# The last block of stage two in another order, in a two-layer transformer kernel

### Which function is being tuned?

```python
xn = _layernorm(x)
q = (x @ W_q.T).reshape(b, s, N_HEADS, HEAD_DIM).transpose(0, 2, 1, 3)
c_kv = x @ W_dkv.T
k = (c_kv @ W_uk.T).reshape(...)
v = (c_kv @ W_uv.T).reshape(...)
scores = jnp.einsum('bhqd,bhkd->bhqk', q, k)
scores = jnp.where(causal, -jnp.inf, scores)
attn = jax.nn.softmax(scores / np.sqrt(HEAD_DIM), axis=-1)
ctx = jnp.einsum('bhqk,bhkd->bhqd', attn, v)
...
g = jnp.einsum('th,ih->ti', xf, gate_w) * gate_s
u = jnp.einsum('th,ih->ti', xf, up_w) * up_s
hdn = jax.nn.silu(g) * u
out = jnp.einsum('ti,hi->th', hdn, down_w) * down_s
...
x = x + attention(xn) + feed_forward(xn)
```

### Which lines change?

The constants EARLY and AHEAD go up by one. The last block of stage two gets a list of its own: the latent projection c stands right after the second query projection, four maxima stand ahead of each gated product, and four more behind the last. The two down products of that block become four steps dn of one tile each, with their additions da as steps of their own; two maxima stand ahead of each addition and two behind it, and the first four scores stand ahead of the first and behind the second piece. The fourth stack (step 3) is loaded with the first three, and stacks 4 and 5 later, among the first scores. The wait of what reuses stage two's memory now names the new steps.

```diff
--- before.py
+++ after.py
@@ -51,9 +51,10 @@
 RIGHT = "right"
 LEAD = 16
 LAG = 3
+RING = ("mx", "mt", "ct", "fa", "fb", "dn")
 CT_LATER = 2
-EARLY = 3
-AHEAD = 2
+EARLY = 4
+AHEAD = 3
 STAGED = 16 * 6
 NSTK = 6
 QUARTERS = 4
@@ -119,6 +120,10 @@
     plan = [("xb2", 0), ("xT", 0, 0), ("w2", 0), ("xT", 0, 1), ("w2", 1), ("w2", 2), ("w2", 3), ("w2s",), ("w2p", 5), ("w2", 4)]
     for b in range(NB):
         nxt = chain(b + 1) if b + 1 < NB else dict.fromkeys(chain(0), [])
+        if b == NB - 1:
+            plan += [("q", b, 0), ("f1", b, 0), ("q", b, 1), ("st", b, 0), ("c", b), ("f1", b, 1), ("f1", b, 2), ("v", b, 0),
+                     ("f1", b, 3), ("k", b, 0), ("f1", b, 4), ("k", b, 1), ("st", b, 1), ("f1", b, 5), ("v", b, 1)]
+            break
         plan += [("q", b, 0)] + nxt["qT"]
         if b == 0:
             plan += [("w2d",), ("w2", 6), ("w2p", 7)]
@@ -128,8 +133,8 @@
         plan += [("st", b, 1)] + nxt["oT'"] + [("f1", b, 5)] + nxt["wo"] + nxt["wo'"] + [("v", b, 1)]
         if b == NB - 2:
             plan += [("ld", *s) for s in STEPS[:EARLY]]
-        plan += [("d1", b, 0)]
-        plan += nxt["xT"] + [("d1", b, 1)] + nxt["xT'"]
+        if b < NB - 1:
+            plan += [("d1", b, 0)] + nxt["xT"] + [("d1", b, 1)] + nxt["xT'"]
     return plan
 
 
@@ -170,7 +175,7 @@
     maxima, ends, begins, turn = [], [], [], []
     for n, s in enumerate(steps):
         begins.append(len(maxima))
-        if n < NSTK:
+        if n < EARLY:
             maxima.append(("ld", *s))
         for u, unit in enumerate((i, c, e) for i in range(TPB) for c in range(s[0] + 1) for e in range(2)):
             maxima.append(("mx", *s, *unit))
@@ -200,7 +205,7 @@
         count = TPB * (s[0] + 1)
         for kt in range(count):
             goal = min(len(maxima), max(goals.pop(0), ends[n] + LEAD))
-            loaded = n + NSTK - (n > 0)
+            loaded = n + NSTK - 1 if n else EARLY + kt // TPB
             if loaded < len(steps):
 
                 goal = min(goal, begins[loaded])
@@ -212,6 +217,8 @@
             plan.append(("sxd" if kt >= TPB * s[0] else "sx", *s, kt))
             if kt == count - 1 and n > 0 and n - 1 + NSTK < len(steps):
                 plan.append(("ld", *steps[n - 1 + NSTK]))
+            elif n == 0 and kt in (TPB - 1, 2 * TPB - 1):
+                plan.append(("ld", *steps[EARLY + kt // TPB]))
             units(goal)
             products.append(("pv", *s, kt))
             if kt % 2 and len(products) > LAG:
@@ -243,32 +250,26 @@
 
 
     plan2, plan3 = stage2_plan(), stage3_plan()
-    loads = [("ld", *s) for s in STEPS[:NSTK]]
+    loads = [("ld", *s) for s in STEPS[:EARLY]]
     first = [s for s in plan3 if s[0] in ("sx", "sxd")][:TPB]
     plan3 = [s for s in plan3 if s not in loads + first]
     cut = plan3.index(("mx", *STEPS[AHEAD], 0, 0, 0))
     head = [s for s in plan3[:cut] if s[0] in ("mx", "mr", "mt")]
-    plan3 = [s for s in plan3 if s not in head]
     b = NB - 1
 
     def take(n):
         return [head.pop(0) for _ in range(min(n, len(head)))]
 
 
-    hooks = [("q", b, 1), ("f1", b, 0), ("f1", b, 1), ("f1", b, 2), ("c", b), ("v", b, 0), ("f1", b, 3), ("k", b, 0),
-             ("f1", b, 4), ("k", b, 1), ("f1", b, 5), ("v", b, 1)]
     plan = []
     for s in plan2:
-        if s == ("d1", b, 0):
-            plan += first[:2]
-        if s == ("d1", b, 1):
-            plan += first[2:]
+        if s[:2] == ("f1", b):
+            plan += take(4)
         plan.append(s)
-        if s in hooks:
-            plan += take(3)
-        if s == ("v", b, 1):
-            plan += take(len(head))
-    return stage1_plan() + plan + loads[EARLY:] + plan3
+    plan += take(4) + first[:2]
+    for i in range(TPB):
+        plan += [("dn", b, i)] + take(2) + [("da", b, i)] + take(2) + first[2:] * (i == 1)
+    return stage1_plan() + plan + [s for s in plan3 if s not in plan]
 
 
 SIGNALS3 = {
@@ -276,6 +277,8 @@
     "mx": [("mx_done", 1), ("mx_red", 1)],
     "mr": [("m_all", 1)],
     "mt": [("m_turned", 1), ("m_neg", 1)],
+    "dn": [("down2_done", 1)],
+    "da": [("ffn_added", 1)],
     "sx": [("s_done", 1), ("p_exp", 1)],
     "sxd": [("s_done", 1), ("p_exp", 1), ("p_masked", 1)],
     "pv": [("pv_done", 1)],
@@ -379,7 +382,7 @@
         s12.close()
         early = ExitStack()
         ks01 = sb("ks01", [P, 2, T], F32R, early, RIGHT)
-        qs02 = sb("qs02", [P, 3, BLK], F32R, early, RIGHT)
+        qs_early = sb("qs_early", [P, 4, BLK], F32R, early, RIGHT)
         cmask = sb("cmask", [P, BLK], F32, early, RIGHT)
         junk = sb("junk", [P, 2, BLK], BF16, early, RIGHT)
         mT = sb("mT", [2 * TPB, 2, P], F32R, early, RIGHT)
@@ -388,7 +391,7 @@
 
         pr = sb("pr", [P, 4, 2, BLK], F32, early, RIGHT)
         ks_late = sb("ks_late", [P, 4, T], F32R, s23)
-        qs_late = sb("qs_late", [P, 3, BLK], F32R, s23)
+        qs_late = sb("qs_late", [P, 2, BLK], F32R, s23)
 
         ks = [ks_late[:, i, :] for i in range(4)] + [ks01[:, 0, :], ks01[:, 1, :]]
 
@@ -397,7 +400,7 @@
             n = TURN[j, p]
             return ks[(n - QUARTERS) % NSTK] if n >= QUARTERS else ks01[:, n % 2, tiles(n // 2, 2 * BLK)]
 
-        qs = [qs02[:, i] for i in range(3)] + [qs_late[:, i] for i in range(3)]
+        qs = [qs_early[:, i] for i in range(4)] + [qs_late[:, i] for i in range(2)]
         cxT = sb("cxT", [P, 2, 2 * P], F32, s23)
         rden = sb("rden", [P, 2, 2, 4], F32, s23)
         cx = sb("cx", [P, 2, TPB, D], F32, s23)
@@ -442,8 +445,8 @@
                 wait(eng, name, last(kinds))
 
         def stage2_over(eng):
-            for name, kinds in (("nat_done", "d1"), ("nat_free", "d1"), ("col_lo", "k"), ("T2_hi", "xT"), ("T2_lo", "xT"),
-                                ("h2_hi", "f1"), ("h2_lo", "f1"), ("o_gate", "out")):
+            for name, kinds in (("nat_done", "v"), ("nat_free", "v"), ("col_lo", "k"), ("T2_lo", "xT"),
+                                ("h2_lo", "f1"), ("down2_done", "dn"), ("o_gate", "out")):
                 wait(eng, name, last(kinds))
             for which in range(2):
                 eng.wait_ge(S[f"staged{NB - 1}{which}"], STAGED)
@@ -486,7 +489,8 @@
 
         bank_free = {"T": "T_lo", "qT": "T2_lo", "oT": "T2_lo", "xT": "T2_lo", "proj": "z_done", "down": "res_done",
                      "out": "nat_free", "wo": "nat_free", "v": "nat_free", "d1": "nat_free",
-                     "mx": "mx_red", "mt": "m_neg", "ct": "cx_norm", "fa": "fin_lo", "fb": "fin_sum"}
+                     "mx": "mx_red", "mt": "m_neg", "ct": "cx_norm", "fa": "fin_lo", "fb": "fin_sum",
+                     "dn": "ffn_added"}
 
 
         banks_of, before_in_bank = {}, {}
@@ -513,7 +517,8 @@
         def wait_bank(pe, step):
 
             for user in before_in_bank[step]:
-                wait(pe, bank_free[user[0]], user)
+                done = ("da", *user[1:]) if user[0] == "dn" else user
+                wait(pe, bank_free[user[0]], done)
 
         block = ctx.enter_context(nc.Block())
 
@@ -572,7 +577,7 @@
                         wait(sp, "T2_done", ("qT", NB - 1, 1))
                         wait(sp, "o_gate", last("out"))
                         sp.dma_start(cmask[:], A["causal"]).then_inc(S["cmask_in"], 16)
-                    if s == 3:
+                    if s == EARLY:
                         stage2_over(sp)
                     if s >= NSTK:
                         jj, pp = STEPS[s - NSTK]
@@ -735,6 +740,12 @@
                     product(pe, gu[f % 2][:, 1, :], lambda a, k: wu1[:, a, k, tiles(m)], rhs, KD)\
                         .then_inc(S["gu2_done"], 1)
 
+                elif kind == "dn":
+                    _, b, i = step
+                    wait(pe, "h2_lo", ("f1", b, M1 - 1))
+                    wait_bank(pe, step)
+                    product(pe, bank_of(step)[:, 0:D], lambda a, m: hT2[:, a, m, tiles(i)], lambda a, m: wd1[:, a, m, :], M1)\
+                        .then_inc(S["down2_done"], 1)
                 elif kind == "mx":
                     _, j, p, i, c, e = step
                     slot = TURN[j, p] % NSTK
@@ -1167,6 +1178,13 @@
                     dve.scalar_tensor_tensor(hr2[:, f % 2, :], gu[f % 2][:, 1, :], gus1[:, m:m + 1], tg2[:, f % 2, :],
                                              ALU.mult, ALU.mult).then_inc(S["h2_raw"], 1)
 
+                elif kind == "da":
+                    _, b, i = step
+                    n = TPB * b + i
+                    wait(dve, "down2_done", ("dn", b, i))
+                    wait(dve, "xb2_done", ("xb2", b))
+                    dve.tensor_tensor(x[:, n, :], bank_of(("dn", b, i))[:, 0:D], x[:, n, :], ALU.add)\
+                        .then_inc(S["ffn_added"], 1)
                 elif kind == "mx":
                     _, j, p, i, c, e = step
                     units = at["mx_done", step] - 1
@@ -1220,6 +1238,8 @@
                     _, j, i = step
                     n = TPB * FINISH.index(j) + i
                     wait(dve, "fin_done", step)
```

(2 more changed lines are left out.)

### Where does the old version spend its time?

One profiled execution on the slowest core, in us unless ns is written; L12 is line 12 of the kernel. 1 busy time (PEld: TensorE's weight loads), 2 busy tenths in 40 slices (PEclk: granted clock), 3 DMA queues, 4 the chain that ended last, 5 costly groups with the idle time before them and its releaser, 6 DMA issues. The chain is left out here.

```text
span 987.1 us, 17014 instructions
## 1 busy us (share of the span) xinstructions
PE 857.9 (87%) x5944; PEld 577.2 (58%) x5944; DVE 662.7 (67%) x1574; ACT 428.6 (43%) x624; POOL 236.6 (24%) x279
## 2 busy tenths in 40 slices
PE   4689989898858989887898899999998999999997
PEld 3578788687836878764644444544444544444445
DVE  5653846647577575746356786788887788888823
ACT  3331322323033232312235553567665566666773
POOL 3742734525144232411101110010100110101011
PEclk9799999999859999998758995999999999999998
DMA  9000000000131121240121221121101211121001
GB/s 309 1 0 2 0 2 0 1 1 1 45 105 65 64 78 60 91 146 31 64 76 48 67 66 33 56 66 43 59 17 43 67 35 54 42 83 34 18 2 43
DMA packets 26241, 49.81 MB, mean 50 GB/s; under 512 B 3312, under 2 KB 12272, under 8 KB 25376
## 3 DMA queue, kind: packets, MB, share of 16 engines
q1 hardware_dynamic: 26160, 48.72, 15.5%
HBM read 33.77 MB, written 14.81 MB: 49 GB/s over the span
## 5 line engine op out<-in xcount | busy, mean ns | idle before, releaser
L1181 DVE TENSOR_REDUCE mxp<-bank 128x1 f32<-128x512 f32 x384 | 243.7, 684 | 48.1 <-PE bank L745 46.9
L931 ACT ACTIVATE pr<-pairA 128x1024 f32<-128x1024 f32 (+1 forms) x160 | 150.5, 941 | 154.7 <-PE pairA L765 153.0
L785 PE MATMUL bank<-pr,vv 128*32 128x256 f32 (+1 forms) x2304 | 174.6, 392 | 0.9 <-ACT cxT L941 0.9
L1323 POOL TENSOR_SCALAR_AFFINE_SELECT pr<-pr 128x256 f32<-128x256 f32 x128 | 51.2, 408 | 440.3 <-ACT pr L931 440.0
L931 ACT ACTIVATE pr<-pairB 128x1024 f32<-128x1024 f32 (+2 forms) x160 | 136.2, 851 | 13.8 <-PE pairB L765 12.7
L1186 DVE CUSTOM_DVE_ANT_0 junk<-bank,cmask 128x128 bf16<-128x128 f32 (+3 forms) x256 | 116.6, 486 | 22.8 <-PE bank L745 22.3
L785 PEld LDWEIGHTS bank<-pr,vv 128*32 128x32 f32 x2304 | 68.0, 113 | 66.9 <-issue 30.9
L745 PE MATMUL bank<-ks_late,qs_late 48*128 48x512 f32 (+2 forms) x200 | 70.7, 416 | 11.0 <-DVE mxp L1181 6.8
L745 PE MATMUL bank<-ks_late,qs 48*128 48x512 f32 (+3 forms) x176 | 61.4, 405 | 10.1 <-DVE mxp L1181 6.4
L1280 POOL TENSOR_TENSOR hT<-hr,hT 128x512 fp32r<-128x512 f32 x36 | 46.4, 1291 | 95.8 <-ACT hT L852 95.8
L745 PE MATMUL bank<-ks,qs 48*128 48x512 f32 (+3 forms) x160 | 57.5, 442 | 13.1 <-DVE mxp L1181 7.2
(11 more groups left out here) (168 smaller groups left out, 1494.3 us busy)
## 6 DMA issues: line engine op xcount, KB each, us to landing
scr_q<-qks SPq DMA_DIRECT2D x24, 256.0 KB
scr_k<-qks SPq DMA_DIRECT2D x24, 256.0 KB
ks_late<-scr_k SPq DMA_DIRECT2D x10, 392.0 KB
qs<-scr_q SPq DMA_DIRECT2D x34, 96.0 KB
qs_late<-scr_q SPq DMA_DIRECT2D x30, 96.0 KB
ks<-scr_k SPq DMA_DIRECT2D x8, 294.0 KB
ks_late<-scr_k SPq DMA_DIRECT2D x8, 294.0 KB
ks<-scr_k SPq DMA_DIRECT2D x6, 392.0 KB
```

Of the source, the lines that this page charges most:

```text
L785: mm = pe.matmul(bank[0][32 * c:32 * c + 32, lo - hf * 2 * P:2 * P], vv[:, kt, 2 * p + e, :], pr[:, g % 4, e, lo:(hf + 1) * 2 * P], start= ...
L931: act.activation(pr[:, g % 4, :, off:], gu[g % 2][:, :, off:], ACT.Exp, scale=QK_SCALE)\
L1181: dve.tensor_reduce(to, scores[:], AX_X, ALU.max).then_inc(S["mx_red"], 1)
L1323: pool.affine_select(out=square, in_=square, compare_op=ALU.is_ge, fill=0.0, base=0, pattern=[[0, 2], [1, P]], channel_multiplier=-1).then ...
```

### What were the times without the change?

| | before |
|---|---|
| median of three runs | 983.58 us (983.1 to 991.06) |
| the profiled execution's own time | 988.86 us |
| its span | 987.1 us |
| mean granted TensorE clock | 0.929 |
| TensorE (PE) busy | 857.9 us, 87% |
| VectorE (DVE) busy | 662.7 us, 67% |
| ScalarE (ACT) busy | 428.6 us, 43% |
| GpSimd (POOL) busy | 236.6 us, 24% |

### What happened to the run time?

The kernel now needs 1.0% more time.

The changed kernel took 992.82 us in the median (986.97 to 1009.6, 20 runs), the kernel before 984.02 us in the 20 runs beside it: a ratio of 1.0101, with a 95% interval of 1.0075 to 1.0127. The profiled runs alone would say the opposite (spans of 985.2 and 987.1 us), and the slices of the two pages show why.

The account below looks back on a forecast made before the run. TensorE, with holes waiting for score banks, was taken to bound the stretch: waits of 18.4 plus 5 us, summed as 23.6 against 13.9, add 8 to 10 us, less a few for clock; 988 us, 8 times in 10 between 975 and 1000.

Parts of the forecast that it names:

- That no work was removed, and that waits decide: Last block of stage two: no matmul is removed, total work stays the same, and TensorE's holes are what counts.
- The sum of the waits: TensorE in the last block of stage two: 23.6 us of holes against 13.9, about 8 to 10 us longer.
- The waits listed for the gated part: Before the down pieces: 2.2 us three times, 3.4 behind key projections, 1.3 twice at the start, 2.6 latent; 18.4 in all.
- The waits behind the four down pieces: Each down piece waits for two reductions and an addition, about 1.3 us, 5 us more in all.
- The two groups behind key projections: Groups of maxima where a key projection's copy and difference come ahead of the reductions on VectorE: 3.4 us of wait.
- The fourth maximum of a group: Ahead of gated products: three banks take three maxima; the fourth needs a reduction 3.0 us after the gated product ended.
- The latent projection directly behind the second query projection: Last block of stage two: the latent projection, now following the second query projection at once, waits 2.6 us.
- The clock: Half-speed spell as stage three opens: where it falls may shift, so a few us come off the sum.
- The strongest way to the other side: Opening of stage three: 33 us spell, worth 10 us, stays away and fewer holes open; about 973 us; over 1% faster 0.22.

### Why was the prediction right, and where a term was mis-sized?

The forecast was 988 us, between 975 and 1000, "within 1%" the likeliest and "slower by over 1%" the next; 992.82 us and a ratio of 1.0101 (1.0075 to 1.0127) came, right at the edge between the two. The time moved for the reason forecast, waits of TensorE in the last block of stage two. That it came within 5 us of the forecast is in part luck, as the terms below show.

**The main cause.** The change makes TensorE wait for score banks (the three PSUM banks that the maxima, the transpositions and now the down pieces go through in turn) while VectorE works through a list in which the step that frees the needed bank stands too late. With the additions of the four down pieces ahead of the maxima that follow them, and nothing else changed, the kernel went from 1.0101 to 0.9957 of the time before. The stretch from the first down product to the first probability product (the down part) shrank from 26.2 to 17.6 us. The rest lies in what comes before it in the last block, from the first query projection on (the gated part): with its new order alone, the kernel is 3.7 us above before at an equal granted clock (by a fit of all timed runs against their mean clock), with 16.7 us of waits there in place of 12.2. What its order does to the clock is open; over all runs that kernel's median was 996.29 us at a mean clock of 0.931, where before had 985.37 at 0.937.

**That no work was removed, and that waits decide: right.** TensorE ran as many matmuls in the last block as before, and the block became 14.3 us longer.

**The sum of the waits: right in total, by luck to the tenth.** The forecast was 23.6 us after, against 13.9 before. The trace has 17.2 in the gated part and 6.4 in the down part, 23.6, against 13.8. Inside the sum the terms were off both ways. The waits listed for the gated part add up to 18.6 us and not to the 18.4 given, so with four times 1.3 the sum is 23.8. The waits behind the four down pieces were put at 1.3 us each, and measured 1.42 to 1.83. The two groups behind key projections were put at 3.4 us each; one measured 3.04. The other had only three maxima in it, as one of its four steps was the collection of row maxima: nothing waits in it, and two short waits behind it come to 0.9 us.

**The fourth maximum of a group: right at products 0, 1, 2 and 5, wrong at product 3 and behind the last one.** The forecast had the fourth maximum wait for a bank, as there are three; at products 0, 1, 2 and 5 the trace has the fourth step wait 1.60, 1.68, 2.44 and 3.04 us for a reduction. With three in place of four ahead of gated products 2 to 5, the wait ahead of product 2 went from 2.44 us to none. That kernel lost the gain again, most of it in a wait of 4.13 us for a DMA, because the same edit delayed the transposition of the maxima. At product 3 and behind the last product, put at 2.2 us each, the waits measured 2.15 and 2.57 us but were others: the second and the first maximum of the group waited for the bank of a value projection that VectorE had not yet copied out. With three maxima ahead of products 2 to 5 they were still 1.45 and 1.36 us.

**The latent projection directly behind the second query projection, 2.6 us: the wait was right, its worth was wrong.** It measured 2.83 us. With the projection put back behind gated product 1, 1.9 us of the wait went into the next two groups, 1.49 us for a DMA opened further on, and the kernel gained nothing (993.7 and 993.8 us at an equal clock). VectorE was late for everyone there; a wait ahead of one step is not that step's price.

**The clock: the term that was mis-sized.** The forecast took a few us off the sum for a spell that may shift. The clock did shift, but the new waits brought costs of clock as well. In the down part the changed kernel ran at 0.70 of full clock. With the additions first, the same matmuls took 3.8 us less at 0.89. So their place cost 4.8 us in waits and nearly as much again in slower matmuls. Over the block the traces have 9.8 us more waits and 4.4 us more busy time; against that, the half-clock spell behind it ended near 523 us and not near 527. The two effects of the clock nearly cancel in the medians: the waits alone, 984.0 plus 9.7, would be 993.7, where 992.8 was measured. The few us taken off for the clock were the term that was too large, and that the waits alone come so near is luck, since the slower matmuls were in no term.

**The strongest way to the other side** was that the half-clock spell at the opening of stage three, priced at 10 us, does not come, and fewer waits open. The changed kernel didn't do that. But the case was a real one. With the changed kernel's additions first, and with the four pieces in the old gated part and their additions first, that spell was absent from the trace; the second was 1.5% faster than before (974.66 us in the median of four runs).

**Left open.** The two halves of the change cost 3.7 and 4.2 us alone and 10.8 us together, at an equal clock. The other 2.8 us come only with the additions between the maxima; with the additions first, the new gated part costs 3.8 us on top of the pieces, as it does alone. Why they cost more with the new gated part was not isolated. Nor was what decides, run by run, whether the long spell comes: the kernel before had two of 25 runs near 973 us at mean clocks of 0.953 and 0.956, with no step moved.

### What carries over to other kernels?

Where engines walk one common list of steps, what frees a buffer should stand directly behind what filled it, on an engine that is idle anyway: four additions of 0.42 us, moved ahead of two reductions each, were worth 1.4% here. Count the buffers against the steps that are queued behind a slow one: with three banks the fourth step waits (2.44 us ahead of gated product 2, none with three steps), however much slack the reducing engine shows in the page. Look too at who holds the bank: a value projection not yet copied out stopped the second maximum for 2.15 us. And look at a TensorE wait twice, once for itself and once for the clock of the matmuls behind it. Before you believe a difference of 1%, compare kernels at an equal clock and in the raw times: the first hides what the change does to the clock, the second carries what the run happened to get.

### What did the runs show of the hardware?

VectorE takes its instructions in their order. The Trainium skill, page "TensorE: Matmul & The Clock Gate", section "Architectural detail: the array is 16× 32×32, not 1× 128×128", says that ScalarE and VectorE are strictly first in, first out. The trace of the changed kernel agrees: the operand of the addition that started at 489.11 us had been complete since 487.7, and two reductions ahead of it in VectorE's list ran first.

The granted clock has two levels here, 2.4 and 1.2 GHz (1.00 and 0.50); values between are stretches that hold both. The low one often comes with waits, but not behind each. The six gate matmuls behind the changed kernel's wait of 2.44 us took 2.93 us, where six take 1.67 us with three maxima in the group and no wait. Yet the six of the latent projection took 1.68 us directly behind a longer wait, and the low level came only at the products behind it (2.60 us for six):

```profile
437.99 1.68 PE L458 MATMUL bank<-xT,wc 128*128 128x512 f32 x6 [2.83 <-DVE qks L1003]
...
444.20 2.60 PE L458 MATMUL pairB<-xT,wu 128*128 128x512 f32 x6
```

Where the down part holds as many waits as in the changed kernel (6.4 to 6.6 us), its clock was 0.62 to 0.76 in four traces; with the additions first (1.5 and 2.2 us of waits) it was 0.89 and 0.94 in two. The Trainium skill has it, in the section “Part 1: The HAM clock gate (the "warmup" mystery)” of the page "TensorE: Matmul & The Clock Gate", that the throttled state is the default and activity releases it. The down parts agree with that; the stretch shown next does not.

What I had not expected is that the low level can stay for long although TensorE is busy. These are windows of the kernel before, out of the 33 us at half clock as stage three opens, and of the full clock behind them:

```profile
500.00:505.00 5.00, 5.00 (x29) 2.42 (x27) 2.74 (x7) 2.01 (x3) 0.82 (x2) 0.50 0.52 171
505.00:510.00 5.00, 4.62 (x27) 2.25 (x26) 2.92 (x9) 1.82 (x4) 0.82 (x2) 0.50 0.07 29
...
515.00:520.00 5.00, 5.00 (x36) 2.47 (x40) 2.36 (x8) 1.98 (x3) 0.60 (x2) 0.50 0.32 84
...
530.00:535.00 5.00, 3.95 (x42) 1.97 (x42) 3.81 (x12) 3.38 (x5) 0.53 (x2) 1.00 0.09 26
```

TensorE was busy for all 5 us of the first and of the third, at half clock, and less busy, with 3.95 us, in the last, at full clock. With the additions moved, the mean clock of the whole run was higher in both pairs of kernels that differ in nothing else: 0.952 and not 0.940 (10 and 20 runs), and 0.953 and not 0.943, which rests on four runs between 0.939 and 0.965. By the slope of the fit a hundredth is worth 7.0 us; by the traces, 33 us at half clock cost 10 us (two query steps lay 17.19 us apart at the low level and 11.99 us at the high one) and lower the mean by 0.5 × 33 / 987 = 0.017, which is 6 us a hundredth, nearly the same.
